# Three-pass second product, per-tile second weights and earlier stores in an attention and mixture-of-experts layer

## The edit

The number of expert tiles is no longer rounded up from 71 to 72. The second product takes three float32r passes over high and low parts in place of one float32 pass. ScalarE and VectorE make those parts of the gated tile (gTh, gTl) and of the second weights (w2h, w2l). The second weights of an expert tile are loaded from DRAM for that tile (512 KB) by the SyncE queue one step ahead, where before all eight stood in SBUF. VectorE takes over the small index copies from GpSimd, and gathers run four tiles ahead. Result buffers go from two to four; the first 12 shared results are added into DRAM by an accumulating DMA, where VectorE added the rows before. The first weights come one per tile from the SyncE queue, ScalarE makes all their high parts and VectorE all their low parts. The end of attention is reordered, and the last pair is finished tile by tile out of PSUM.

```diff
 NX = (2 * T + E * (P - 1)) // P
-NX += NX % 2
...
+        w2h = sbuf(sb, "w2h", [P, 2, IC, GRP], F32R)
+        w2l = sbuf(sb, "w2l", [P, 2, IC, GRP], F32R)
+        eo_b = sbuf(sb, "eo_b", [P, 2, D])
         jx = sbuf(sb, "jx", [P, NX, E])
...
+        def result(q0):
+
+            return eo[:, q0 % 4, :] if q0 % 4 < 2 else eo_b[:, q0 % 4 - 2, :]
 
...
                 load(q, q)
             weights(0)
+            sp.wait_ge(sim_s, 4 * NT)
+            sp.dma_start(sh2_raw[:, :, :], w2T[E, :, :].rearrange("(c p) n -> p c n", p=P)).then_inc(sh2_in, 16)
+            load(3, 3)
+            store_rows(NT - 2, 0)
             weights(1)
-            store_rows(NT - 2, 0)
-            sp.wait_ge(sim_s, 4 * NT)
-            sp.dma_start(sh2[:, :, :], w2T[E, :, :].rearrange("(c p) n -> p c n", p=P)).then_inc(sh2_in, 16)
-            load(3, 3)
             weights(2)
             weights(3)
             store_rows(NT - 1, 1)
             sp.wait_ge(wo_s, 2 * NT)
             load(4, 4)
+
+            def load_second(q, q0):
+
+                b = q0 % 2
+                if q0 >= S1 + 2:
+                    sp.wait_ge(w2_lo, row(q, q0) - 1)
+                    settled(sp)
+                e = nc.values_load(expert_of[0:1, bass.ds(row(q, q0), 1)], engines=[mybir.EngineType.SP], min_val=0,
+                                   max_val=E - 1, skip_runtime_bounds_check_because="it is a count cut off at E - 1")
+                sp.dma_start(w2_raw[:, b, :, :],
+                             w2T[bass.ds(e, 1), :, :].rearrange("a (c p) n -> p (a c) n", p=P)).then_inc(w2_in[b], 16)
 
...
             def step(q, q0):
                 par = q0 % 2
+                if q0 + 1 == S1:
+                    sp.wait_ge(experts_s, 1)
+                if kind(q0 + 1) == "ex":
+                    load_second(q + 1, q0 + 1)
                 for k in ((5, 6) if q0 == 3 else (q0 + 3,)):
                     if kind(k) == "sh":
                         sp.wait_ge(*place_free(k, k))
                         load(k, k)
-                if 1 <= q0 <= S1:
-                    for k in ((0, 1, 2) if q0 == 3 else (q0 - 1,)):
-                        sp.wait_ge(*taken(k, k))
-                        sp.dma_start(eo_d[k * P:(k + 1) * P, :], eo[:, k % 2, :]).then_inc(eo_out[k % 2], 16)
+                if 3 <= q0 < E - 1:
+                    weights(q0 + 1)
...
+            def z_store(k, k0):
+                if k0 == 0:
+                    for i in x2_out:
+                        pool.wait_ge(i, 32 * NT // 2)
+                pool.wait_ge(*taken(k, k0))
+                pool.dma_start(eo_d[k * P:(k + 1) * P, :], result(k0), accum_op=ALU.add).then_inc(eo_out[k0 % 4], 16)
...
             def gather(q, q0):
 
                 b = place(q0)
-                pool.wait_ge(*place_free(q, q0))
-                settled(pool)
-                pool.tensor_copy(idxc[:, b, :], idx_u[:, bass.ds(row(q, q0), 1)]).then_inc(idxc_s, 1)
                 pool.wait_ge(idxc_s, row(q, q0) + 1)
                 settled(pool)
...
                 pool.wait_ge(dstc_s, row(q, q0) + 1)
                 settled(pool)
                 if q0 == S1:
-                    pool.wait_ge(zero_out, 16 * (NT + 2))
+                    pool.wait_ge(zero_out, 16 * (NT + 4))
                     for i in eo_out:
-                        pool.wait_ge(i, 16 * S1 // 2)
-                pool.indirect_dma_start(out=eo_d, out_offset=bass.IndirectOffsetOnAxis(dstc[:, par, :], 0),
-                                        in_=eo[:, par, :], in_offset=None, compute_op=ALU.add).then_inc(exo_out[par], 16)
+                        pool.wait_ge(i, 16 * S1 // 4)
+                pool.indirect_dma_start(out=eo_d, out_offset=bass.IndirectOffsetOnAxis(dstc[:, q0 % 4, :], 0),
+                                        in_=result(q0), in_offset=None, compute_op=ALU.add).then_inc(exo_out[q0 % 4], 16)
+
...
-                        pool.wait_ge(idx_s, 1)
-                        for i in x2_out:
-                            pool.wait_ge(i, 32 * NT // 2)
...
+            def second_hi(q, q0):
+                par = q0 % 2
+                act.wait_ge(w2_in[par], 8 * (row(q, q0) - par) + 16)
+                if q0 >= S1 + 2:
+                    act.wait_ge(eo_s, q - 1)
+                act.activation(w2h[:, par, :, :], w2_raw[:, par, :, :], ACT.Copy).then_inc(w2_hi, 1)
+
+            def take_shared(q, q0):
+
+                act.wait_ge(eo_s, q + 1)
+                if 4 <= q0 < S1:
+                    act.wait_ge(*stored(q - 4, q0 - 4))
+                dst = result(q0) if q0 < S1 else zs[:, q0 - FIRST, :]
+                act.activation(dst, bank[6 + q0 % 2][:, :], ACT.Copy).then_inc(res_s2, 1)
+
...
                 turned(q - 1, q0 - 1)
+                if kind(q0) == "ex":
+                    second_hi(q, q0)
+                if 0 <= q0 - HIGH_AT < E:
+                    weight_hi(q0 - HIGH_AT)
                 if q0 < NQ:
                     silu(q, q0)
                 if kind(q0 - 1) == "ex":
 
                     act.wait_ge(eo_s, q)
-                    act.wait_ge(*stored(q - 3, q0 - 3))
-                    act.activation(eo[:, 1 - par, :], bank[6 + 1 - par][:, :], ACT.Copy,
...
-
-                    act.wait_ge(eo_s, q)
-                    act.activation(zs[:, q0 - 1 - FIRST, :], bank[6 + 1 - par][:, :], ACT.Copy).then_inc(res_s2, 1)
-                if 3 <= q0 < 3 + E - 1:
-                    weight_hi(q0 - 2)
-                if q0 == 3:
-                    act.wait_ge(wo_s, 2 * NT)
-                if q0 in (3, 4):
-                    for e in (2 * q0 - 2, 2 * q0 - 1):
-                        act.dma_start(w13_f[e][:, :, :], w13T[e, :, :].rearrange("(c p) n -> p c n", p=P))\
-                           .then_inc(w13_in[e], 16)
-                if 5 <= q0 < 9:
-                    for e in (2 * q0 - 10, 2 * q0 - 9):
-                        act.dma_start(w2e[:, e, :, :], w2T[e, :, :].rearrange("(c p) n -> p c n", p=P))\
-                           .then_inc(w2_in, 16)
+                if kind(q0 - 1) == "sh" and q0 - 1 < NQ - 2:
...
             def expert_out(q, q0):
                 par = q0 % 2
-                pe.wait_ge(gt_s, q + 1)
+                pe.wait_ge(gt_lo, q + 1)
                 if q0 >= 2:
                     pe.wait_ge(*taken(q - 2, q0 - 2))
                 if q0 == 0:
-                    pe.wait_ge(sh2_in, 16)
-                if q0 == S1:
-                    pe.wait_ge(w2_in, 16 * E)
+                    pe.wait_ge(sh2_lo, 1)
                 if kind(q0) == "ex":
-                    w2 = w2e[:, bass.ds(expert_at(row(q, q0)), 1), :, :].rearrange("p a c n -> p (a c) n")
+                    pe.wait_ge(w2_lo, row(q, q0) + 1)
+                    hi, lo = w2h[:, par, :, :], w2l[:, par, :, :]
                 else:
-                    w2 = sh2[:, :, :]
+                    hi, lo = sh2h[:, :, :], sh2l[:, :, :]
                 for m in range(IC):
-                    mm = pe.matmul(bank[6 + par][:, :], gT[:, par, m, :], w2[:, m, :], start=(m == 0), stop=(m == IC - 1))
+                    for k, (a, b) in enumerate(((gTh, hi), (gTh, lo), (gTl, hi))):
+                        mm = pe.matmul(bank[6 + par][:, :], a[:, par, m, :], b[:, m, :], start=(m == 0 and k == 0),
+                                       stop=(m == IC - 1 and k == 2))
                 mm.then_inc(eo_s, 1)
...
-            def weight_lo(e):
+            def weight_lo(e, half):
+                c = slice(half * DC // 2, (half + 1) * DC // 2)
                 dve.wait_ge(f_hi, e + 2)
-                dve.tensor_tensor(w13l[:, e, :, :], w13_f[e][:, :, :], w13h[:, e, :, :].bitcast(F32),
-                                  ALU.subtract).then_inc(f_lo, 1)
+                ins = dve.tensor_tensor(w13l[:, e, c, :], w13_f[e][:, c, :], w13h[:, e, c, :].bitcast(F32), ALU.subtract)
+                if half == 1:
+                    ins.then_inc(f_lo, 1)
...
-            def add_residual(q, q0):
+            def turned_low(q, q0):
                 par = q0 % 2
-                dve.wait_ge(eo_s, q + 1)
+                dve.wait_ge(gt_s, q + 1)
+                if q0 == 0:
+                    dve.wait_ge(x2_out[0], 32 * NT // 2)
                 if q0 >= 2:
-                    dve.wait_ge(*stored(q - 2, q0 - 2))
-                dve.tensor_tensor(eo[:, par, :], bank[6 + par][:, :], rows_of(q0), ALU.add).then_inc(res_s2, 1)
+                    dve.wait_ge(eo_s, q - 1)
+                dve.tensor_tensor(gTl[:, par, :, :].rearrange("p c n -> p (c n)"), bank[4 + par][:, 0:I],
+                                  gTh[:, par, :, :].rearrange("p c n -> p (c n)").bitcast(F32), ALU.subtract)\
+                   .then_inc(gt_lo, 1)
+
+            def second_low(q, q0):
+                par = q0 % 2
+                dve.wait_ge(w2_hi, row(q, q0) + 1)
+                dve.tensor_tensor(w2l[:, par, :, :], w2_raw[:, par, :, :], w2h[:, par, :, :].bitcast(F32), ALU.subtract)\
+                   .then_inc(w2_lo, 1)
 
...
```

(195 more changed lines are left out.)

99 lines of the change are left out of this document (49 added, 50 removed).

## What the kernel has to compute

```python
# T = 4096 tokens, D = 512, E = 8 experts, top 2, inner width I = 256, float32
x = layernorm(x + attention(x))                 # banded attention, 8 heads of 128
scores = softmax(x @ gate_w.T)
weights, idx = top_k(scores, 2)
g  = silu(x @ w1[e].T) * (x @ w3[e].T)          # of the chosen experts
eo = g @ w2[e].T
y  = sum(weights * eo)                          # over the two chosen experts
z  = (silu(x @ ws1.T) * (x @ ws3.T)) @ ws2.T    # shared expert, every token
x = layernorm(x + y + z)
```

## Where the time went without the edit

| | us |
|---|---|
| median of 3 runs | 1658.03 |
| profiled execution, its own time | 1656.27 |
| its span in the trace | 1654.5 |
| TensorE matmul busy | 1608.0 (97%) |
| VectorE busy | 820.9 (50%) |
| ScalarE busy | 654.7 (40%) |
| GpSimd busy | 706.5 (43%) |

### One profiled run, no edit

The page is one execution under the profiler, slowest core; times in us unless marked ns, Lnnn a source line. Parts: engine busy times, 40 slices in busy tenths (PEclk is TensorE's granted clock), DMA queues, the critical chain, the costliest instruction groups (busy, mean ns, idle before and its releaser), DMA issues.

```text
span 1654.5 us, 31031 instructions
## 1 busy us (share of the span) xinstructions
PE 1608.0 (97%) x9466; PEld 1352.2 (82%) x9467; DVE 820.9 (50%) x2239; ACT 654.7 (40%) x1564; POOL 706.5 (43%) x774
## 2 busy tenths in 40 slices
PE   7999999999999999999999999897999999999997
PEld 6898999899999989998999899875677777777764
DVE  5555556655655656566556655565222222222365
ACT  4444334433443344334334433443233333333455
POOL 3323333333343243333432433433555555555465
PEclk9899999999999999999999999999999999999999
DMA  8112111110111020111111201348355555556686
GB/s 287 35 62 60 33 33 52 44 32 32 52 43 32 32 63 32 32 32 63 32 32 32 63 32 32 115 139 270 87 102 103 102 102 103 102 104 126 198 302 234
DMA packets 83916, 143.19 MB, mean 87 GB/s; under 512 B 10664, under 2 KB 27560, under 8 KB 83328
## 3 DMA queue, kind: packets, MB, share of 16 engines
q1 hardware_dynamic: 59792, 95.96, 17.6%
q0 software_dynamic: 18304, 38.24, 13.2%
q10 hardware_dynamic: 5776, 8.43, 1.9%
HBM read 94.75 MB, written 56.76 MB: 92 GB/s over the span
## 4 chain that ended last, share of the span: by engine, by line
PE 92%; DMA 3%; DVE 2%; issue 1%; POOL 1%; ACT 1%; SPq 0%; ACTq 0%; POOLq 0%; DVEq 0%
PE bank L1151 32%; PE bank L1076 16%; PE bank L1245 11%; PE bank L1103 10%; PE bank L1226 7%; PE bank L1200 6%; PE bank L1184 3%; PE bank L1213 3%; PE bank L1050 3%; DMA bx<-x_d 1%; PE bank L1086 1%; DMA passing<-in_wqkvT 1%; DMA bx<-x_d,idxc 0%; DVE zs L1740 0%; POOL w13l L719 0%
## 5 line engine op out<-in xcount | busy, mean ns | idle before, releaser
L1151 PE MATMUL bank<-wh,xh 128*128 128x512 f32 (+2 forms) x896 | 338.8, 378 | 2.8 <-DVE wl L1355 2.8
L1151 PE MATMUL bank<-wl,xh 128*128 128x512 f32 (+2 forms) x896 | 327.5, 365 | 0.0
L1151 PE MATMUL bank<-wh,xl 128*128 128x512 f32 (+2 forms) x896 | 326.7, 365 | 0.0
L668 POOL TENSOR_TENSOR rnorm<-ssmax,nhalf 128x4 f32<-128x4 f32 x128 | 131.8, 1030 | 389.8 <-DVE ssmax L1391 384.6
L1151 PEld LDWEIGHTS bank<-wh,xh 128*128 128x128 f32 x896 | 170.1, 190 | 29.7 <-DVE wl L1355 2.2
L1151 PEld LDWEIGHTS bank<-wh,xl 128*128 128x128 f32 x896 | 169.8, 190 | 28.4
L1151 PEld LDWEIGHTS bank<-wl,xh 128*128 128x128 f32 x896 | 170.3, 190 | 22.5
L1377 DVE TENSOR_TENSOR bl<-bank,bh 128x512 fp32r<-128x512 f32 x104 | 71.6, 689 | 179.0 <-ACT bh L830 178.9
L756 POOL DMA_INDIRECT eo_d<-eo,dstc x72 | 115.3, 1602 | 101.4 <-ACT eo L1015 76.4
L1245 PE MATMUL bank<-woh,oh 128*128 128x256 f32 (+1 forms) x512 | 147.5, 288 | 0.9 <-DVE xr L1461 0.9
L1245 PE MATMUL bank<-wol,oh 128*128 128x256 f32 (+1 forms) x512 | 144.8, 283 | 0.0
(11 more groups left out here) (201 smaller groups left out, 3490.4 us busy)
## 6 DMA issues: line engine op xcount, KB each, us to landing
eo_d<-zero_d SPq DMA_DIRECT2D x34, 256.0 KB, 3.0
xt<-in_xT SPq DMA_DIRECT2D x33, 256.0 KB, 3.2
xr<-in_x SPq DMA_DIRECT2D x32, 256.0 KB, 2.7
x_d<-xr SPq DMA_DIRECT2D x32, 256.0 KB, 2.1
eo_d<-xr SPq DMA_DIRECT2D x32, 256.0 KB, 2.3
bx<-x_d SPq DMA_DIRECT2D x32, 256.0 KB, 5.7
ga<-eo_d SPq DMA_DIRECT2D x16, 512.0 KB, 5.4
gb<-eo_d SPq DMA_DIRECT2D x16, 512.0 KB, 6.9
```

The lines of the kernel that those rows point to most:

```text
L668: pool.tensor_tensor(rnorm[:, :], ssmax[:, :], nhalf[:, :], ALU.pow).then_inc(rn_s, 1)
L1151: mm = pe.matmul(b[:, 0:n], a[:, par, c, :], wt[:, c, cols], start=(c == 0 and k == 0), stop=(c == DC - 1 and k == 2))
```

## Forecast, written ahead of the run

The prediction took TensorE to bound the kernel where the change acts. From 1658 us it took 36 (three passes), 5 (dropped tile) and 15 (hand-over) and added 2 (late loads): 1604 us, between 1587 and 1632; end and low parts about cancel.

## Timing with the edit

| | before | after |
|---|---|---|
| median, us | 1657.74 | 1620.78 |
| range, us | 1657.03 to 1659.5 | 1618.08 to 1621.63 |
| profiled execution, us | 1656.27 | 1618.08 |
| its span, us | 1654.5 | 1616.3 |

The account below looks back on a forecast made before the run.

Parts of the forecast that it names:

- The bound and the three-pass product: All 103 tiles: TensorE bounds; six float32r matmuls take 1.37 us, each tile loses 0.35 us, 36 us in total.
- The step that failed: Last 20 tiles: extra low parts on VectorE beside the additions cost about 3 us, as much as the end gives.
- One tile fewer: 5 us: Expert tiles: dropping the 72nd expert tile gives 5 us more.
- The hand-over: 15 us of 24 counted: Hand-over: spreading weight loads and moving low parts to VectorE removes 15 us of TensorE's waits of 18.13 and 5.82 us.
- The end: 3 us by finishing the last pair by tiles: End of the kernel: finishing the last pair by tiles gives about 3 us.
- The new load: Expert tiles: 512 KB per tile holds the DMA engines 1.6 us, with gathers and scatters 4.6 of 4.78 us; it fits.
- the way to slower: Expert tiles: second-weight load, split and buffer release in turn set a 6 us pitch; about 1690 us; slower had chance 0.06.
- 2 us for late loads: Expert tiles: 2 us added to the forecast time for loads that come late.

## Looking back

### Why the prediction was right on the direction and counted too much

The forecast was 1604 us, between 1587 and 1632 us, and 1620.8 us was measured: inside the range, with 37 us gained where 54 us were forecast.

**The bound and the three-pass product.** The prediction said that TensorE bounds the expert tiles and that a tile's pitch falls from 5.13 to 4.78 us. 4.78 us was measured. This is the main cause of the faster kernel: with the second product put back into one float32 pass, and all else of the change kept, the kernel took 1643.0 us against 1620.8 us, and the spans differ by 25.5 us (the ratios to the kernel before, 0.9924 and 0.9774, by as much). The other parts of the change make the rest, 12.7 us between the spans. The Trainium skill, FP8 and Floating Point Precision, TensorE Precision Notes, says that true float32 takes four passes through the array; by that rule three passes in place of four save a quarter. The trace agrees nearly: 1.72 us became 1.36 us, a fifth less.

**The step that failed: the last 20 tiles.** The prediction counted the saving of 0.35 us in all 103 tiles, 36 us, and charged 3 us for the low parts of the gated tile that VectorE has to make beside its additions in the last 20 tiles. That 3 us is the term that failed. With TensorE's wait for these low parts taken away the 20 steps took 96.4 us against 103.5 us before, which is the saving that was counted; with the wait they took 106.4 us, so it cost 10 us. Two more kernels with these tiles unchanged took 111.3 and 111.5 us for them, in one run each, so 10 us is the least. In the first 12 tiles no saving can be seen either, where 4 us were counted: with the float32 product put back the first expert tile began at 1152.1 us, within the 1149.5 to 1153.8 us of the kernels with three passes. That spread is as large as what was looked for.

**Why the last 20 tiles got slower.** The prediction's 3 us added up work and did not follow the order. The second product now waits for gTl, which VectorE makes behind the next tile's split; that split waits for ScalarE, which first copies the last result and normalises two tiles; and the copy waits for the second product. The ring reads in the timeline of the changed kernel (start us, us, engine, line, operation):

```profile
1526.35 0.60 ACT L1020 ACTIVATE zs<-bank 128x512 f32<-128x512 f32 x1 [1.51 <-PE bank L1155]
1526.85 1.51 ACT L1060 ACTIVATE oo<-ga,nm,rs 128x512 f32<-128x512 f32 x2
...
1528.26 0.58 ACT L872 ACTIVATE bh<-bank 128x512 fp32r<-128x512 f32 x1
...
1528.87 0.69 DVE L1442 TENSOR_TENSOR bl<-bank,bh 128x512 fp32r<-128x512 f32 x1 [0.53 <-ACT bh L872]
...
1529.48 0.41 DVE L1719 TENSOR_TENSOR gTl<-bank,gTh 128x256 fp32r<-128x256 f32 x1
...
1529.95 0.50 PE L1155 MATMUL bank<-sh2h,gTh 128*128 128x512 f32 x1 [0.21 <-DVE gTl L1719]
```

Second product to second product this is 5.29 us. The product is itself a part of this ring, so three passes help here too: with the float32 product in the same order the steps were 5.62 us. Before, that product waited only for ScalarE's copy of the gated tile, and the pitch was 5.13 us. Where VectorE also adds a pair, the step takes up to 6.7 us. With the wait for the low part taken away in these tiles, and every engine's work kept, the 20 steps fell from 106.4 to 96.4 us and the kernel to 1602.9 us, 0.9681 of the kernel before against 0.9774. Putting only ScalarE's row operations later brought the steps without an addition to 4.8 us, but the steps behind an addition grew, and the total of 1615.9 us can't be told from the changed kernel's.

**VectorE's additions.** They took 1.22 us alone and up to 3.07 us where GpSimd had begun to add the next pair. Where VectorE began first it still took 1.22 to 1.23 us, and GpSimd's addition took 3.4 to 3.5 us in place of 2.4 us. The additions of the kernel before spread as far, 1.2 to 3.2 us, but there no second product waited behind them for a low part. The Trainium skill, GPSIMD Engine Reference, Specifications, says that the two engines share their SBUF interfaces and contend when a VectorE instruction has two SBUF inputs. The trace agrees: this one has two, while the low part, with one input in PSUM, stays at 0.41 us beside an addition of GpSimd. Which of the two engines began first decides which of them loses the time, as the section on the hardware shows.

**One tile fewer: 5 us.** This was right. From the first to the last expert tile the kernel gained 28.8 us, against 5.1 us for the tile and 24.5 us for 70 steps of 0.35 us.

**The hand-over: 15 us of 24 counted, and 4 us more from the cheaper product of 12 tiles.** It gained 13.0 us in the profiled run of the changed kernel, and 15.0 to 17.2 us in the three kernels with three passes that change only what comes later. Of it, 2.6 us lie ahead of the first shared tile, which begins at 1072.1 us in place of 1074.7 us. The prediction read two rows of the chain, 18.13 us of a token load and 5.82 us of GpSimd's low part, as waits of TensorE. They are how long the load was under way and how long GpSimd worked: TensorE waited for the load for 9.0 us at most, and the step that GpSimd's part held up took 9.2 us where 5.1 us are usual (5.3 us after the change). The prediction took the token load to stand behind the weight loads, and expected spreading them to remove the wait. TensorE's waits for tokens in the kernel before (us in total, times, longest) and for low parts in the changed one:

```profile
PE bank L1050 <- DMA bx<-x_d: 10.5, 2, 9.0
```

```profile
PE bank L1155 <- DVE gTl L1719: 7.9, 2, 7.3
```

The wait for tokens did go, from 9.0 us at the longest to 1.3 us, but a wait of 7.3 us for a low part came: the first result store, issued at 1103.5 us, took 18.9 us to land, and ScalarE waited for its buffer. Halving the weight loads left it at 18.1 us, and storing without adding left it at 17.2 us. In the kernels that leave this stretch alone it took 15.5 to 18.9 us. So neither the bytes of the weights nor the adding is what makes the store slow; the cause stays open. The later start of the store on GpSimd and the indexed writes of the slot table beside it were not tried apart.

**The end: 3 us by finishing the last pair by tiles.** In the profiled runs it gained nothing (17.3 us before, 17.9 us after). The last low part stands behind the finish of the tile before it on VectorE, and the last product waited 3.31 us for it. With that low part moved ahead, on top of the later row operations, the wait was 0.93 us, and the stretch from the last but one second product to the end went from 13.7 to 12.3 us. But counted from the start of the last first product that end took 18.6 us against 18.0 us, as VectorE's last addition had taken 3.24 us in place of 1.25 us; a shorter end is not shown. In that run the granted clock was 0.50, the 1.2 GHz level, over the 10 us that hold the last product, after 10 us in which TensorE had been busy for 6.6 us; its six passes took 2.9 us, where six passes take 1.36 us at full clock. With only the row operations later they also took 2.9 us, so the clock is not what tells the two apart.

**The new load, and the way to slower.** The prediction put the DMA engines at 4.6 of 4.78 us, 0.97, and allowed 2 us for late loads. The share was 0.88, and one gather came late, with 6.7 us to land, which made one tile 7.9 us long. The rival pitch of 6 us from load, split and release in turn did not appear: all but a few of the 71 expert tiles were 4.78 us apart.

By terms, in spans: 54 us predicted, 38 us measured. The last tiles miss 7 us, the end 3.6 us, the hand-over 6 us; the expert tiles, with the 2 us for late loads counted there, gave 1 us more.

### What to carry to other kernels

A saving on the bounding engine counts tile by tile, so list the stretches in which another wait ends last before multiplying by the number of tiles. When a product gets a new operand, follow the ring that goes through it in every stage: the same 0.4 us low part left the expert tiles at the pitch of TensorE's own work and cost 10 us in the last 20, where its engine and its feeder had other work ahead of it. A row of the chain tells how long a transfer was under way, not how long the engine waited for it. And a slow transfer among large loads is no proof that the loads make it; halve them and look.

### What the runs showed of the hardware

From 1110 to 1120 us, just after the hand-over, the DMA engines were busy for shares of 0.88 to 1.30 and moved only 164 to 185 GB/s, in the kernel before, in the changed one, with half the weight bytes and with plain stores. In the expert tiles the same engines moved 218 GB/s at a share of 0.88. So a DMA share near 1 doesn't mean that many bytes are moved, and fewer bytes need not lower it.

In the last tiles VectorE and GpSimd both add 128x1024 float32 with both inputs in SBUF. Where two such additions overlapped, the one that began later took longer, in every such pair of the kernel before, the changed one and the two with ScalarE's row operations later. In the changed kernel VectorE began 0.1 us ahead, and GpSimd took 3.39 us in place of 2.39 us:

```profile
1525.22 1.23 DVE L1828 TENSOR_TENSOR zs<-zs,ga 128x1024 f32<-128x1024 f32 x1
1525.33 3.39 POOL L798 TENSOR_TENSOR ga<-ga,gb 128x1024 f32<-128x1024 f32 x1
```

In the kernel with the later row operations and the last low part moved ahead GpSimd began 0.2 us ahead, and VectorE took 3.24 us in place of 1.22 us:

```profile
1588.66 2.40 POOL L798 TENSOR_TENSOR ga<-ga,gb 128x1024 f32<-128x1024 f32 x1 [1.06 <-DMA gb<-eo_d]
1588.89 3.24 DVE L1830 TENSOR_TENSOR zs<-zs,ga 128x1024 f32<-128x1024 f32 x1 [1.59 <-ACT zs L1020]
```
